# Attention steps in turns of four, row maxima by the bank, and element-wise work moved from VectorE to ScalarE and GpSimd

## The diff under test

Steps go in turns of four (with eight buffers of `prob` in place of four). A row maximum is filled and reduced bank by bank, with a semaphore count for each, and a small reduction joins the halves of a block. Each of V's jobs handles one key tile (eight in place of four). VectorE no longer does work with two operands in SBUF: the normalisation of `o`, the split of `x` and the sums over the experts go to GpSimd, the products with the gates to ScalarE, and the experts are loaded for each image through two buffers. The low part of Q and K is taken straight from the bank SB, after ScalarE has written the high part from it. The sums `z` are laid over four groups of 32 columns of TensorE, 256 wide, and written, as two of the four `conv3` jobs are, to the second or first bank of MS. `mix3` is gone: `conv3` uses 64 rows. The shifted half of `hpad` is written by ScalarE and not by a DMA.

```diff
...
-PBUF = 4
+PBUF = 8
...
-TURNS = STEPS // 2
-MID = {0: [("qk", 0, 5)], 1: [("qk", 0, 7)], 2: [("row", 0, 1)], 3: [("proj", -1, 2)], 4: [("gnb", 1, 0)],
-       5: [("router", -1, 0)], 6: [("row", 0, 2)], 8: [("qk", 1, 0)], 9: [("qk", 1, 2)], 10: [("row", 0, 3)],
-       11: [("v", 1, 1)], 12: [("v", 1, 3)], 13: [("conv3", -1, 0)], 14: [("row", 1, 0)], 15: [("qk", 1, 4)]}
-LATE = {0: [("qk", 0, 6)], 1: [("proj", -1, 0)], 2: [("proj", -1, 1)], 3: [("gna", 1, 0)], 4: [("proj", -1, 3)],
-        8: [("qk", 1, 1)], 9: [("qk", 1, 3)], 10: [("v", 1, 0)], 11: [("v", 1, 2)], 13: [("conv3", -1, 1)],
-        14: [("conv3", -1, 2)], 15: [("conv3", -1, 3)]}
-HALVES = {0: [("z", -1, 3)], 4: [("z", 0, 0)], 8: [("z", 0, 1)], 11: [("conv1", -1, 0)],
-          12: [("conv2a", -1, 0), ("conv2", -1, 0)], 13: [("z", 0, 2)]}
...
+BATCH = 4
+TURNS = STEPS // BATCH
+PLACES = {1: [("qk", 0, 6)], 2: [("proj", -1, 0)], 3: [("row", 0, 1)], 4: [("gna", 1, 0), ("proj", -1, 1)],
+          5: [("gnb", 1, 0), ("qk", 0, 7)], 8: [("proj", -1, 2)], 9: [("proj", -1, 3)], 10: [("router", -1, 0)], 11: [("row", 0, 2)],
+          12: [("qk", 1, 0)], 15: [("qk", 1, 1)], 16: [("qk", 1, 2)], 19: [("v", 1, 0), ("row", 0, 3), ("v", 1, 1), ("v", 1, 2)],
+          21: [("v", 1, 3)], 22: [("qk", 1, 3)], 24: [("v", 1, 4)], 25: [("v", 1, 5)], 26: [("v", 1, 6)], 27: [("row", 1, 0)],
+          28: [("v", 1, 7)], 29: [("qk", 1, 4)], 30: [("qk", 1, 5)]}
+HALVES = {2: [("z", 0, 0)], 4: [("z", 0, 1), ("conv1", -1, 0)], 5: [("conv2a", -1, 0), ("conv2", -1, 0), ("z", 0, 2)],
+          6: [("conv3", -1, 0), ("conv3", -1, 1)], 7: [("conv3", -1, 2), ("conv3", -1, 3), ("z", 0, 3)]}
...
-AHEAD = 4
+AHEAD = 5
...
-MIX_LATE = {5: 1, 6: 1, 7: 1, 8: 1, 9: 1, 10: 2}
+WORK = {1: [("qk", 0, 6)], 2: [("proj", -1, 0)], 3: [("row", 0, 1), ("stats", 1, 0), ("stats", 1, 1), ("recip", -1, 3), ("gna", 1, 0)],
+        4: [("proj", -1, 1), ("gnb", 1, 0)], 7: [("qk", 0, 7)], 8: [("proj", -1, 2)], 9: [("proj", -1, 3)],
+        10: [("router", -1, 0), ("gates", -1, 0), ("row", 0, 2)], 14: [("qk", 1, 0), ("qk", 1, 1)], 16: [("qk", 1, 2)],
+        18: [("row", 0, 3), ("recip", 0, 0)], 22: [("recip", 0, 1), ("qk", 1, 3)], 26: [("recip", 0, 2), ("row", 1, 0)],
+        27: [("conv3", -1, 0), ("conv3", -1, 1)], 29: [("qk", 1, 4)], 31: [("qk", 1, 5), ("conv3", -1, 2), ("conv3", -1, 3)]}
+ACT_WORK = {6: [("normal", 1, 0)], 9: [("normal", 1, 1)], 11: [("product", -1, 0), ("product", -1, 1)], 13: [("product", -1, 2)],
+            14: [("product", -1, 3)], 15: [("product", -1, 4)], 16: [("product", -1, 5)], 18: [("product", -1, 6)],
+            19: [("product", -1, 7)]}
+POOL_WORK = {4: [("deviations", 1, 0)], 6: [("affine", 1, 0)], 7: [("norm", -1, 3)],
+             10: [("split", 1, 0), ("split", 1, 1), ("gates", -1, 0)], 11: [("mix", -1, 1)], 14: [("mix", -1, 2), ("mix", -1, 3)],
+             15: [("mix", -1, 4)], 16: [("mix", -1, 5)], 18: [("mix", -1, 6), ("mix", -1, 7)], 19: [("norm", 0, 0)],
+             24: [("norm", 0, 1)], 31: [("norm", 0, 2)]}
+LOADS = {2: [("v1", 0, 0)], 17: [("xin", 2, 0)], 21: [("xin", 2, 1), ("xin", 2, 2)], 29: [("xin", 2, 3)]}
...
+            def load_expert(i, e):
+                wait(sp, mix_chain, (E - 1) * i + (max(1, e - 2) if e >= 2 else e - 1))
+                sp.dma_start(ex[:, e % 2, :], experts[:, e, :]).then_inc(ex_loaded[e % 2], 16)
...
+            def mix_add(i, e):
+                pool.wait_ge(product_ready, E * i + e + 1)
+                if e == 1:
+                    wait(pool, filled["conv3"], 4 * i)
+                    others = ex[:, 0, :]
+                else:
+                    pool.wait_ge(mix_chain, (E - 1) * i + e - 1)
+                    others = mix[:, :]
+                nc.gpsimd.tensor_tensor(mix[:, :], others, ex[:, e % 2, :], ALU.add).then_inc(mix_chain, 1)
+            def normalise_o(i, f):
+                pool.wait_ge(z_back[f], 32 * i + 32)
+                pool.wait_ge(o_saved, BLOCKS * i + f + 1)
+                nc.gpsimd.tensor_tensor(o[:, f // NH, px(f % NH)], o[:, f // NH, px(f % NH)], rz[:, f % 2, :],
+                                        ALU.mult).then_inc(o_norm, 1)
+            def split_x(i, c):
+                pool.wait_ge(xn_ready, 2 * i + c + 1)
+                wait(pool, filled["qk"], 8 * i)
+                nc.gpsimd.tensor_tensor(x_lo[:, c, :], xin[:, c, :], x_hi[:, c, :].bitcast(F32),
+                                        ALU.subtract).then_inc(xsplit_ready, 1)
...
-                    for t in (0, 1):
-                        kt = 2 * f + t
-                        last = split_mm(bank[:, t * C:t * C + C], lambda w, c: w[:, c, kt * P:kt * P + P],
-                                        lambda m, c: m[:, c, 2 * C:3 * C], ((x_hi, w_hi), (x_lo, w_hi), (x_hi, w_lo)))
+                    last = split_mm(bank[:, 0:C], lambda w, c: w[:, c, f * P:f * P + P],
+                                    lambda m, c: m[:, c, 2 * C:3 * C], ((x_hi, w_hi), (x_lo, w_hi), (x_hi, w_lo)))
                 elif kind == "z":
                     pe.wait_ge(add_done, adds_reading(i, KT * f + KT - 1))
-                    for a in range(2):
-                        last = nc.tensor.matmul(bank[own(a), :], ones[:, 0:D], psum_p[:, f % 2, a, :], start=True, stop=True)
+                    wait(pe, max_read, fills)
+                    if isinstance(i, int) and (i, f) == (B - 1, BLOCKS - 1):
+                        for a in range(2):
+                            last = nc.tensor.matmul(MS[own(a), 0, :], ones[:, 0:D], psum_p[:, f % 2, a, :], start=True, stop=True)
+                    else:
+                        for g in range(4):
+                            last = nc.tensor.matmul(MS[32 * g:32 * g + 32, 0, 0:HALF // 2], ones[:, 0:32],
+                                                    psum_p[:, f % 2, g // 2, g % 2 * (HALF // 2):g % 2 * (HALF // 2) + HALF // 2],
+                                                    start=True, stop=True)
...
-                    last = nc.tensor.matmul(bank, mix3[:, hf, oc * P:oc * P + P], h2[:, :], start=True, stop=True)
+                    wait(pe, max_read, fills)
+                    last = nc.tensor.matmul(bank, mix[own(hf), M1 + M2 + oc * P:M1 + M2 + oc * P + P], h2[own(hf), :], start=True, stop=True)
...
-            def max_fill(i, b, m):
+            def max_fill(i, b, m, lent):
+                for kind, of, f in lent:
+                    pe.wait_ge(read[kind], done(kind, of, f))
                 p, hf = b // NH, b % NH
                 h = 2 * p + m // QT
                 if m == 0:
                     pe.wait_ge(qk_lo, 8 * i + 4 * p + 3 + hf)
                     for f in range(4 * p, 4 * p + 3) if hf == 0 else (4 * p + 3,):
                         pe.wait_ge(dup_loaded[f], 32 * i + 32)
-                pe.wait_ge(max_read, 32 * i + 8 * b + m)
                 q0 = hf * HALF + m % QT * P
                 for nh in range(NH):
-                    last = nc.tensor.matmul(MS[:, nh, :], Q1[:, h, q0:q0 + P], K1[:, h, px(nh)], start=True, stop=True)
-                last.then_inc(max_filled, 1)
+                    pe.wait_ge(max_read, 2 * (32 * i + 8 * b + m) - 1 + nh)
+                    nc.tensor.matmul(MS[:, nh, :], Q1[:, h, q0:q0 + P], K1[:, h, px(nh)], start=True, stop=True).then_inc(max_filled, 1)
...
-                kind, di, f = all_jobs(TURNS - 1, isinstance(i, int) and i == 1, False)[-1]
-                held = [("row", 0, 0)] if first else [(kind, i - 1 + di, f)]
-                for t in range(TURNS):
-                    for half, place in ((0, MID), (1, LATE)):
-                        if t < TURNS - 1:
-                            scores(i, 2 * t + 2 + half)
-                        elif not last:
-                            scores(i + 1, half)
-                        at = fill_at(i, 2 * t + half, last)
-                        if at:
-                            max_fill(*at)
-                        for kind, di, f in jobs_of(place, t, first, last):
-                            job(kind, i + di, f, held)
-                            held = [(kind, i + di, f)]
-                    pv(i, 2 * t)
-                    pv(i, 2 * t + 1)
-                    for kind, di, f in jobs_of(HALVES, t, first, last):
-                        job(kind, i + di, f, [] if kind == "conv2" else held)
+                held, lent = [("row", 0, 0)], []
+                if not first:
+                    ended = [j for j in all_jobs() if not (isinstance(i, int) and i == 1 and j[1] < 0)]
+                    held = [(kind, i - 1 + di, f) for kind, di, f in ended if not borrows(kind, f)][-1:]
+                    lent = [(kind, i - 1 + di, f) for kind, di, f in HALVES.get(TURNS - 1, []) if (kind, di, f) in ended and borrows(kind, f)]
+                for n in range(STEPS):
+                    if n + 2 < STEPS:
+                        scores(i, n + 2)
+                    elif not last:
+                        scores(i + 1, n + 2 - STEPS)
```

(152 more changed lines are left out.)

306 lines of the change are left out of this document (140 added, 166 removed).

## The program it belongs to

```python
# layer 0: group norm, attention of 4 heads of 64 over 1024 positions, projection
xn = group_norm(x, gn_w, gn_b)                      # 32 groups
qkv = jnp.einsum('oc,bchw->bohw', qkv_w, xn) + qkv_b[None, :, None, None]
q, k, v = jnp.split(qkv, 3, axis=1)                 # each (16, 4, 64, 1024)
attn = softmax(jnp.einsum('bhdm,bhdn->bhmn', q, k) / math.sqrt(head_dim), axis=-1)
out = jnp.einsum('bhmn,bhdn->bhdm', attn, v).reshape(b, c, h, w)
x = x + jnp.einsum('oc,bchw->bohw', proj_w, out) + proj_b[None, :, None, None]
# layer 1: convolutions whose weights are mixed from 8 experts for each image
rw = sigmoid(x.mean(axis=(2, 3)) @ router_w.T + router_b)     # (16, 8)
o = relu(_bn(_cond_conv(x, w1, rw, 1, 0), ...))     # 256 -> 64, 1x1; weights: sum_e rw[e] * w1[e]
o = relu(_bn(_cond_conv(o, w2, rw, 1, 1), ...))     # 64 -> 64, 3x3
return relu(_bn(_cond_conv(o, w3, rw, 1, 0), ...) + x)        # 64 -> 256, 1x1
```

## Baseline

| | |
|---|---|
| time, median of 3 | 2117.54 us (2100.87 to 2118.03) |
| the profiled execution's own time | 2096.82 us |
| its span | 2095.0 us |
| PE (TensorE matmul) busy | 1960.1 us, 94% |
| DVE (VectorE) busy | 1440.0 us, 69% |
| ACT (ScalarE) busy | 1045.7 us, 50% |
| POOL (GpSimd) busy | 1118.7 us, 53% |
| chain that ended last | PE 79%, DVE 12%, issue 5%, DMA 2%, ACT 2% |
| granted clock of TensorE | 0.984 of full speed, mean |

### Its profile

One profiled execution on the slowest core, in us unless ns is written; L12 is line 12 of the kernel. 1 busy time (PEld: TensorE's weight loads), 2 busy tenths in 40 slices (PEclk: granted clock), 3 DMA queues, 4 the chain that ended last, 5 costly groups with the idle time before them and its releaser, 6 DMA issues.

```text
span 2095.0 us, 26308 instructions
## 1 busy us (share of the span) xinstructions
PE 1960.1 (94%) x8072; PEld 1061.8 (51%) x8072; DVE 1440.0 (69%) x1638; ACT 1045.7 (50%) x1346; POOL 1118.7 (53%) x533
## 2 busy tenths in 40 slices
PE   4999999999999999999999989999899999999994
PEld 3555555545555455555555545455554555545431
DVE  5658768486784957758586785857858587685743
ACT  3555545454555444555454555454554455554441
POOL 3665555464555545555464564645555555554660
PEclk9999999999999999999999999999999999999997
DMA  3112131121313012130121312113130121301201
GB/s 137 42 26 82 36 101 26 44 74 31 101 31 96 20 36 91 32 105 20 41 81 31 101 30 65 47 36 96 31 101 18 38 87 34 101 24 43 56 27 61
DMA packets 65694, 119.35 MB, mean 57 GB/s; under 512 B 20480, under 2 KB 21248, under 8 KB 65536
## 3 DMA queue, kind: packets, MB, share of 16 engines
q1 hardware_dynamic: 65664, 118.97, 19.4%
HBM read 54.68 MB, written 17.04 MB: 34 GB/s over the span
## 4 chain that ended last, share of the span: by engine, by line
PE 79%; DVE 12%; issue 5%; DMA 2%; ACT 2%; DVEq 0%; SPq 0%; POOL 0%; ACTq 0%
PE PV L590 19%; PE SB L461 12%; PE S L574 11%; PE MS L555 10%; PE S L577 9%; PE SB L498 5%; PE SB L532 4%; DVE mx L763 4%; DVE mix L854 3%; PE SB L492 3%; PE SB L540 3%; DVE rden L841 2%; PE SB L519 1%; DVE o L836 1%; DVE x_lo L755 1%
## 5 line engine op out<-in xcount | busy, mean ns | idle before, releaser
L447 POOL TENSOR_TENSOR psum_p<-psum_p,prob 128x1024 f32<-128x1024 f32 x384 | 931.1, 2425 | 596.4 <-ACT prob L654 589.0
L763 DVE TENSOR_REDUCE mx<-MS 128x1 f32<-128x1024 f32 x500 | 609.9, 1220 | 416.1 <-PE MS L555 413.9
L654 ACT ACTIVATE prob<-S 128x1024 f32<-128x1024 f32 x512 | 523.7, 1024 | 405.1 <-PE S L577 398.6
L590 PE MATMUL PV<-prob,V 128*64 128x512 f32 x2048 | 506.9, 617 | 0.0
L574 PE MATMUL S<-Q,K 128*128 128x512 f32 x1024 | 455.1, 444 | 2.5 <-DVE mx L910 2.5
L577 PE MATMUL S<-Q,K 128*128 128x512 f32 x1024 | 406.1, 397 | 0.3 <-DMA Q<-mrow 0.3
L555 PE MATMUL MS<-K,Q 128*128 128x512 f32 x1000 | 327.8, 409 | 73.3 <-DVE mx L763 73.2
L574 PEld LDWEIGHTS S<-Q,K 128*128 128x128 f32 x1024 | 194.3, 190 | 264.9 <-issue 231.4
L447 POOL TENSOR_TENSOR psum_p<-prob 128x1024 f32<-128x1024 f32 x64 | 151.7, 2370 | 311.3 <-ACT prob L654 311.3
L590 PEld LDWEIGHTS PV<-prob,V 128*64 128x64 f32 x2048 | 125.5, 137 | 266.4 <-issue 240.5
L555 PEld LDWEIGHTS MS<-K,Q 128*128 128x128 f32 x1000 | 176.5, 188 | 162.5 <-DVE mx L763 131.2
(11 more groups left out here) (126 smaller groups left out, 1879.8 us busy)
## 6 DMA issues: line engine op xcount, KB each, us to landing
xin<-in_x_dram SPq DMA_DIRECT2D x16, 1024.0 KB, 8.7
K<-K SPq DMA_DIRECT2D x128, 128.0 KB, 2.2
Q<-Q SPq DMA_DIRECT2D x128, 128.0 KB, 2.3
rz<-z_dram SPq DMA_DIRECT2D x128, 128.0 KB, 2.9
x<-in_x_dram SPq DMA_DIRECT2D x16, 1024.0 KB, 6.2
out_dram<-y SPq DMA_DIRECT2D x64, 256.0 KB, 2.1
V<-v_next SPq DMA_DIRECT2D x16, 512.0 KB, 6.5
hpad<-hpad SPq DMA_DIRECT2D x16, 289.0 KB, 3.1
```

The costliest lines, as they stand in the source:

```text
L447: nc.gpsimd.tensor_tensor(acc, first_in, prob[:, s % PBUF, :, :], ALU.add).then_inc(add_done, 1)
L590: last = nc.tensor.matmul(PV[own(a), :], V[:, b // NH, kt, a * D:a * D + D], prob[:, s % PBUF, a, :], start=(kt == 0), stop=(kt == KT - 1))
L654: nc.scalar.activation(prob[:, s % PBUF, :, :], S[:, s % 2, :, :], ACT.Exp, scale=D ** -0.5).then_inc(exp_done, 1)
L763: nc.vector.reduce_max(mx[:, b % 2, m:m + 1], MS[:, :, :], AX.XY).then_inc(max_read, 1)
```

## Measured

The edit saved 2.5% of the run time.

| | before | after |
|---|---|---|
| time, median | 2111.98 us (2100.87 to 2118.03) | 2058.31 us (2057.25 to 2059.25) |
| ratio of the times | | 0.9747, 95% interval 0.9711 to 0.9782 |
| span of the profiled execution | 2095.0 us | 2056.9 us |
| TensorE busy | 1960.1 us | 1891.7 us |
| TensorE not busy (span less busy) | 134.9 us | 165.2 us |

The change made the kernel 2.5% faster. The forecast was 2040 us, 1970 to 2110.

What follows compares the result with a forecast made beforehand. TensorE, busy for 1960 of 2095 us, was taken to bound the kernel. From 2117.5 us, less 50 (maxima waits), 20 (turns) and 32 (sums z), plus 24 (bank handovers), came 2040 us, range 1970 to 2110 us.

Steps and rivals of the forecast that it cites:

- a bank could be refilled while the other was read: At the row maxima, TensorE's 73.3 us of waiting for VectorE's reduction of both banks should shrink by about 50 us.
- Turns of four, 20 us: Between score and value products, 8 of 16 changes an image drop; at 0.2 us each 25 us, of which 20 counted.
- The sums z, 32 us: The sums z, 4.1 us an image, should cost half at half the width on four column groups: 32 us saved.
- The third convolution taken to stay as it is, 0 us: The conv3 products on TensorE were left as they are, with no saving counted.
- Handovers of banks, 24 us: On SB and MS, two added bank reads of 0.69 us an image, 1.5 us, add 24 us of TensorE waiting.
- GpSimd off the path: GpSimd's further work lies off the path behind eight buffers; no cost counted.
- VectorE relieved: VectorE, rid of the experts' sums, the normalisation and the split, helps take away about 50 us of maxima waits.

## Afterwards

### Why the prediction was right in total, and where its steps were off

The kernel became 2.5% faster, from 2112.0 to 2058.3 us. The forecast was 2040 us with a range of 1970 to 2110. Its terms came to 52 us less of work on TensorE (turns of four 20, the sums z 32) and 26 us less of waiting (50 saved, 24 added). In the traces the work fell by 68 us and the waiting rose by 30. The two misses have opposite signs, and the range was 140 us wide: that the total held is in part luck.

**The main cause** is that the row maxima are filled and reduced a bank at a time. With this part alone added to the kernel before, it took 2067.9 us in place of 2104.0, 36 us less; with it alone taken out of the changed kernel, that took 2106.2 us, 48 us more, which is the time of the kernel before. TensorE's waits for the maxima were 70.0 us between 200 and 2000 us, and are 10.7 us in the changed kernel; with this part alone they were 39.1 us. The step that a bank could be refilled while the other was read, for about 50 us, was right in mechanism and size.

**The rest of the change** is much work for little. From the kernel before with the bank-wise maxima to the changed kernel, TensorE's busy time falls from 1957.5 to 1891.7 us, 66 us, and its time not busy rises from 110.3 (2067.8 less 1957.5) to 165.2 us, 55 us. What is left is 11 us of the profiled executions, no more than the kernel before moved between the rounds of runs (2112.0 to 2104.0 us).

- *Turns of four, 20 us.* Right in the time, by luck in part: turns of two put back cost 20 us. The forecast counted 0.2 us of TensorE's work for each of 8 changes fewer in an image. Turns of two made TensorE busy for 41 us more, 0.3 us for each of the 128 changes, and half of it turned into waits. The 0.2 us were read off the timeline of the kernel before, 0.34 us in place of 0.23 us after value products, and doubled. The Trainium skill, "TensorEngine Tiling (Array Packing)", section Key Properties, says that changing the tiling mode drains TensorE. The longer gap agrees with a cost there.
- *The sums z, 32 us.* Mechanism right, size a little high: 4.1 us an image became 2.6 us, 25 us over 16 images. The products of one z cover 0.64 us on four column groups, not half of the 1.03 us that they covered on two. No run put z back alone, so what they brought in the time is not shown.
- *The third convolution taken to stay as it is, 0 us.* Missed. The diff had it on 64 rows, the two jobs of a pair on different halves of the rows and in different banks, and the trace shows them starting in the same instant, 1.06 us a pair. With both put on the same rows (that kernel leaves out the second half of the convolution's input) the pair took 1.91 us and the kernel 15.5 us more. The row ranges in the diff were there to be read, as those of z were.
- *Handovers of banks, 24 us.* This was the step that failed in size: the forecast counted two reads of 0.69 us an image. The four jobs that step 19 puts on SB use up the whole term: TensorE waits 9.5, 7.5 and 6.4 us there between 200 and 2000 us, 23 us. But the low parts of Q and K hold SB for 2.3 us after the last product, and cost 17.6 and 15.6 us; z and `y` in MS cost 11.9 and 6.2 us; small reductions before a waiting job cost 4.8 and 3.4 us; and ScalarE's exponentials, in the steady images behind its two writes of K (1.39 us), cost 8.9 us. In that stretch all waits other than for the maxima rose from 2.9 to 95.5 us. The prediction counted two reads an image, where the trace has ten waits of SB and MS an image, of nine kinds.
- *GpSimd off the path.* Nearly right: it is 71% busy, and the only wait for it between 200 and 2000 us is one of 3.7 us.
- *VectorE relieved.* The forecast gave this part of the 50 us. The split and the normalisation did little: back on VectorE they cost 12 us, and the waits before the fills stayed at 10.7 us. The low parts of Q and K did more: with their bank copied to SBUF first, into one buffer, so that it was free early, and both operands in SBUF, the kernel took 2148.0 us, 90 us more. One low part of K then took 1,473 ns in place of 750, and the waits for maxima were 57.6 us in place of 10.7. The mean granted clock was 0.967 in place of 0.989, and by an estimate from these two 48 of the 90 us are clock. The 33 us of waits for Q and K were thus the smaller price of the two. In the kernel before with the bank-wise maxima alone, the waits that remain come behind the normalisation and an experts' sum (1.64 us) and behind low parts of Q from SBUF and an experts' sum (0.97 us).

The terms cannot simply be added: more TensorE work in front of a wait shortens the wait. Each undone saving of occupied time (41 us for the turns, 36 us for the third convolution, part of it clock) showed in the time with half of it or less (20 and 15.5 us). What each of the other handovers would give if it alone were gone, and how much the experts' sums on GpSimd are worth, was not tried.

### What to carry to other kernels

When one engine fills a PSUM tile and another reduces it, split the fill and the read at the bank even if the two reads together take longer (2 x 685 ns for 1,220 ns): what counts is when the first half is free. Before pricing a change that saves time of the bounding engine, list for every shared bank its last reader and its next writer, with the length of the read; in this schedule half of the saved time turned into such waits. And an operation that reads one operand straight from PSUM can be worth the bank that it holds: with that operand in SBUF, one took 1,473 ns in place of 750 beside a busy GpSimd.

### What the runs showed of the hardware

- Two f32 products of 64 rows by 128 columns on different halves of the rows, into different banks, ran side by side: 1.06 us for a pair of jobs against 1.91 us on the same half.
- VectorE with both operands in SBUF took 0.67 to 2.90 us for the same 64x512 operation beside a GpSimd that was 70% busy; with one of them in PSUM 0.73 to 0.76 us.
- Images of the changed kernel come in two lengths with the same waits. The two, from one start of the 3x3 convolution to the next (length, busy time with counts, clock granted, DMA share, GB/s):

```profile
753.32:877.62 124.30, 116.86 (x526) 66.53 (x524) 64.03 (x112) 68.36 (x94) 91.02 (x51) 1.00 0.28 81
...
877.62:1003.47 125.85, 118.36 (x527) 67.28 (x524) 64.01 (x112) 68.37 (x94) 91.06 (x51) 0.99 0.27 80
```

The second is 1.5 us longer, all of it in TensorE's busy time, at a mean granted clock of 0.99 for 1.00. In the kernel that copied the bank of Q and K to SBUF first, 1.6 us after a wait of 1.41 us, products of 512 columns go from 0.23 to 0.43 us apart. The granted clock from 1023.2 to 1026.6 us was 0.51, the lower of its two levels (1.2 for 2.4 GHz):

```profile
1022.80 0.39 PE L583 MATMUL SB<-x_lo,w_hi 128*128 128x512 f32 x1
1023.03 0.44 PE L583 MATMUL SB<-x_hi,w_lo 128*128 128x512 f32 x1
1023.27 0.63 PE L583 MATMUL SB<-x_hi,w_hi 128*128 128x512 f32 x1
1023.70 0.63 PE L583 MATMUL SB<-x_lo,w_hi 128*128 128x512 f32 x1
```
